# Decoder layer: the FFN by single tiles of 128 tokens held stationary, with h turned by DMA

**Trace summary.** How to read it: one execution, slowest core, us unless ns; L and a number is a source line. 1 busy time by engine, 2 the same in 40 slices (tenths; PEclk the granted TensorE clock), 3 DMA queues, 4 the chain that set the end, 5 groups by cost and what they waited for, 6 DMA issues and landing times.

```text
span 1286.8 us, 19995 instructions
## 1 busy us (share of the span) xinstructions
PE 1081.4 (84%) x7045; PEld 661.1 (51%) x7045; DVE 915.4 (71%) x1716; ACT 516.1 (40%) x695; POOL 122.2 (9%) x79
## 2 busy tenths in 40 slices
PE   1575999998698860799999779884899999999997
PEld 0473555554353320455554344332776777786774
DVE  3796778779889968687786988986555655646644
ACT  0436664664632102746556562210233233233321
POOL 0271000000000000000000000000603023112200
PEclk9787999999899985999999989997799999999999
DMA  9940000034025760000004313548212113111102
GB/s 269 387 174 1 2 1 1 1 99 164 11 76 200 262 232 7 1 1 1 1 1 147 115 52 112 199 172 310 82 51 109 80 74 130 65 65 65 65 34 98
DMA packets 48731, 126.08 MB, mean 98 GB/s; under 512 B 8640, under 2 KB 8640, under 8 KB 42308
## 3 DMA queue, kind: packets, MB, share of 16 engines
q1 hardware_dynamic: 28736, 72.88, 15.8%
q0 software_dynamic: 4384, 33.04, 6.6%
q10 hardware_dynamic: 15524, 19.05, 4.3%
HBM read 85.37 MB, written 39.59 MB: 97 GB/s over the span
## 4 chain that ended last, share of the span: by engine, by line
PE 51%; DVE 22%; issue 10%; ACT 8%; DMA 4%; ACTq 4%; DVEq 1%; SPq 0%
PE bank L832 15%; PE bank L741 11%; PE bank L727 10%; PE bank L774 7%; DVE arena L1055 3%; DMA arena<-in_ctx_dram 3%; ACT arena L525 3%; DVE arena L1122 2%; PE bank L712 2%; PE bank L823 2%; DVE arena L1327 2%; ACTq L443 2%; DVE arena L1170 1%; DVE arena L1174 1%; PE bank L840 1%
## 5 line engine op out<-in xcount | busy, mean ns | idle before, releaser
L774 PE MATMUL bank<-arena 128*128 128x512 bf16 x1024 | 232.4, 387 | 9.6 <-DVE arena L1170 9.6
L832 PE MATMUL bank<-arena 128*128 128x256 f16 (+1 forms) x1920 | 225.4, 274 | 1.1 <-ACT arena L604 0.4
L832 PEld LDWEIGHTS bank<-arena 128*128 128x128 f16 (+1 forms) x1920 | 191.8, 101 | 31.4 <-issue 9.3
L741 PE MATMUL bank<-arena 128*128 128x512 f16 x864 | 197.0, 379 | 9.8 <-DVE arena L1108 9.8
L727 PE MATMUL bank<-arena 128*128 128x512 f16 (+3 forms) x1152 | 197.6, 326 | 7.3 <-DVE arena L1089 6.2
L774 PEld LDWEIGHTS bank<-arena 128*128 128x128 bf16 x1024 | 99.8, 99 | 135.0 <-DVE arena L1170 15.2
L727 PEld LDWEIGHTS bank<-arena 128*128 128x128 f16 x1152 | 103.8, 98 | 98.1 <-DVE arena L1089 9.1
L741 PEld LDWEIGHTS bank<-arena 128*128 128x128 f16 x864 | 83.0, 98 | 106.8 <-DVE arena L1108 13.5
L1055 DVE BATCH_NORM_STATS2 arena<-arena 128x6 f32<-128x512 f32 x192 | 127.1, 689 | 8.8 <-issue 4.0
L525 ACT ACTIVATE arena<-arena 128x2048 f32<-128x2048 f32 x32 | 66.5, 2089 | 103.8 <-DVE arena L1055 62.8
L591 ACT ACTIVATE arena<-bank 128x512 f16<-128x512 f32 x64 | 38.1, 596 | 154.7 <-PE bank L823 98.0
(11 more groups left out here) (201 smaller groups left out, 1370.8 us busy)
## 6 DMA issues: line engine op xcount, KB each, us to landing
arena<-in_ctx_dram SPq DMA_DIRECT2D x32, 1024.0 KB, 5.2
arena<-x_spill POOLq DMA_DIRECT2D x16, 1024.0 KB, 6.9
out_dram<-arena SPq DMA_DIRECT2D x16, 1024.0 KB, 3.9
arena<-in_x_dram SPq DMA_DIRECT2D x6, 2048.0 KB, 15.8
x_spill<-arena ACTq DMA_DIRECT2D x6, 2048.0 KB, 7.3
arena<-in_L_ffn_Wu_dram SPq DMA_DIRECT2D x4, 1024.0 KB, 10.9
arena<-in_x_dram SPq DMA_DIRECT2D x4, 1024.0 KB, 12.1
wu_split<-arena POOLq DMA_DIRECT2D x4, 1024.0 KB, 12.2
```

Of the source, the lines that this page charges most:

```text
L741: last = nc.tensor.matmul(PO[t % 2], A[:, la, a:a + P], V[:, h % 2, s, lv, :], start=s == 0 and i == 0, stop=s == t and i == 2)
L774: last = nc.tensor.matmul(SB[t % 2], q1T[:, t, k, :], Q2[:, s % 2, k, :], start=k == 0, stop=k == KC - 1)
L832: last = nc.tensor.matmul(bank[0:m, 0:TG * P], w, hT[:, q, lh, k, :], start=k == 0 and i == 0, stop=k == KC - 1 and i == 2)
```

**Starting point.**

| | before |
|---|---|
| median of 3 runs | 1289.42 us |
| profiled execution, span | 1286.8 us |
| TensorE busy | 1081.4 us (84%) |
| VectorE busy | 915.4 us (71%) |
| ScalarE busy | 516.1 us (40%) |
| GpSimd busy | 122.2 us (9%) |
| mean DMA rate | 98 GB/s |

**Computes.**

```python
x = x + attn(layernorm(x))        # sigmoid attention, 4 heads, causal
x = x + xattn(layernorm(x), ctx)  # fake_quant(x) @ fake_quant(ctx), 1024x2048 @ 2048x2048
x = x + ffn(layernorm(x))

def ffn(h):                                             # HID 2048, BOT 64, RDIM 48, NSLOT 512, VB 128
    query = h @ Wq.T                                    # 2048 -> 64
    router = (query @ Wr.T) @ (aux_keys @ Wr.T).T / sqrt(RDIM) + log_rel
    top = top_k(router, 8)                              # of 512 slots
    w = softmax((query . aux_keys[top]) / sqrt(BOT) + log_rel[top])
    aux_out = (w @ aux_values[top]) @ Wvd.T @ Wvu.T
    learned = gelu(h @ Wu1.T + bu1) @ Wu2.T + bu2       # 2048 -> 512 -> 1
    u = clip(0.5 * log1p(var(h)) / mean(log1p(var(h))) + 2.5 * sigmoid(learned), 0, 5)
    gate = sigmoid(gate_w1 * clip((u - 0.5) / 1.5, 0, 1) + gate_bias)
    return h + where(gate < 0.05, 0, gate) * aux_out
```

**Modification.** The FFN goes by 16 single tiles, its loops written out. A tile of h^T is the stationary operand and the weights stream: 128 columns (query high and low parts side by side) and 64 columns for the query, 512 columns for the uncertainty products. All 32 query products of a tile come first, its 48 uncertainty products behind them, with one bias product from three bf16 parts of bu1. h is no longer transposed by TensorE: ScalarE cuts the high part from h before it is turned, GpSimd the low part, and two DMA transposes on SyncE's queue turn them. The learned row becomes a product with a row sum on VectorE instead of products on TensorE; the softmax's division moves into the gate. The final sum is written over Y, with six buffers for Y instead of four for Y and four for the result. Loads of Y move from GpSimd's queue to SyncE's, and begin when the last spill has landed. In the preparation the weights come laid out by depth, so that the transposes on TensorE go; ScalarE and VectorE cut 2048 columns at a time.

```diff
-TG = 2
-NG = B * NT // TG
+NTT = B * NT
+NY = 6
@@ SyncE
+            def load(n):
+                if n >= NY:
+                    sp.wait_ge(stored[n % NY], 16 * (n // NY))
+                sp.dma_start(Y[:, n % NY, :], x2_d[n]).then_inc(y_loaded[n % NY], 16)
+            def turn(n):
+                sp.wait_ge(hi_ready, n + 1)
+                if n >= 3:
+                    sp.wait_ge(u_ready, n - 2)
+                sp.dma_start_transpose(hT[:, n % 3, 0], hp[:, n % 2, 0, :]).then_inc(ht_landed[n % 3], 16)
+                sp.wait_ge(lo_ready, n + 1)
+                sp.dma_start_transpose(hT[:, n % 3, 1], hp[:, n % 2, 1, :]).then_inc(ht_landed[n % 3], 16)
+            for i in range(len(MOVES)):
+                sp.wait_ge(x2_stored[i], 16 * B + 1)
+            for n in range(4):
+                load(n)
+            turn(0)
+            turn(1)
+            for n in range(NTT + 2):
+                if n + 2 < NTT:
+                    turn(n + 2)
+                if n >= 2:
+                    store(n - 2)
+                if 1 <= n and n + 3 < NTT:
+                    load(n + 3)
@@ GpSimd
+            for n in range(NTT):
+                pool.wait_ge(hi_ready, n + 1)
+                if n >= 2:
+                    pool.wait_ge(ht_landed[(n - 2) % 3], 32 * ((n - 2) // 3 + 1))
+                pool.tensor_tensor(hp[:, n % 2, 1, :], hs[:, n % 2, :], hp[:, n % 2, 0, :], ALU.subtract)\
+                    .then_inc(lo_ready, 1)
+                pool.tensor_tensor(Y[:, n % NY, :], Y[:, n % NY, :], hs[:, n % 2, :], ALU.add).then_inc(yh_ready, 1)
@@ ScalarE, per tile
+            for n in range(NTT + 2):
+                if n < NTT:
+                    query_low(n)
+                if 1 <= n <= NTT:
+                    gate_out(n - 1)
+                    weights_over(n - 1)
+                if n + 2 < NTT:
+                    high(n + 2)
+                if n < NTT:
+                    query_out(n)
+                if 1 <= n <= NTT:
+                    low_high(n - 1)
+                if n < NTT:
+                    gelu(n)
+                    gate_in(n)
+                    expo(n)
@@ TensorE
+            def queries(n):
+                pe.wait_ge(ht_landed[n % 3], 32 * (n // 3 + 1))
...
+                for k in range(KC):
+                    nc.tensor.matmul(q[:, 0:2 * BOT], hT[:, n % 3, 0, k, :], WQT[:, k, :], start=k == 0, stop=False,
+                                     skip_group_check=True)
+                    last = nc.tensor.matmul(q[:, 0:BOT], hT[:, n % 3, 1, k, :], WQT[:, k, 0:BOT], start=False,
+                                            stop=k == KC - 1, skip_group_check=True)
+                last.then_inc(q_ready, 1)
+            def project(n, a, z):
+                if a == 0:
+                    if n >= 2:
+                        pe.wait_ge(gelu_ready, n - 1)
+                    nc.tensor.matmul(banks[n % 2], ones3[0:3, :], brow[0:3, :], start=True, stop=False)
+                for k in range(a, z):
+                    hi, lo = hT[:, n % 3, 0, k, :], hT[:, n % 3, 1, k, :]
+                    nc.tensor.matmul(banks[n % 2], hi, WT[:, 0, k, :], start=False, stop=False)
+                    nc.tensor.matmul(banks[n % 2], hi, WT[:, 1, k, :], start=False, stop=False)
+                    last = nc.tensor.matmul(banks[n % 2], lo, WT[:, 0, k, :], start=False, stop=k == KC - 1)
+                if z == KC:
+                    last.then_inc(u_ready, 1)
+            for n in range(NTT + 2):
+                if n < NTT:
+                    queries(n)
+                    project(n, 0, 4)
+                if n >= 2:
+                    finish(n - 2, 0, 2)
+                if n < NTT:
+                    project(n, 4, 8)
+                if 1 <= n <= NTT:
+                    turn_weights(n - 1)
+                if n >= 2:
+                    finish(n - 2, 2, 4)
+                if n < NTT:
+                    project(n, 8, 12)
+                    turn_query(n)
+                if 1 <= n <= NTT:
+                    low_values(n - 1)
+                if n < NTT:
+                    project(n, 12, KC)
+                    slot_scores(n)
@@ VectorE, per tile
+            for n in range(NTT + 2):
+                if n < NTT:
+                    add_query(n)
+                if n >= 2:
+                    finish(n - 2)
+                if n + 2 < NTT:
+                    normal_h(n + 2)
+                if 1 <= n <= NTT:
+                    gate_out(n - 1)
+                    low_low(n - 1)
+                if n < NTT:
+                    learned(n)
+                    choose(n)
+                    gate_middle(n)
@@ the preparation, ScalarE and VectorE
-                for i in range(4):
-                    q = 4 * blk + i
-                    act.wait_ge(quad_ready, q + 1)
...
+                nc.scalar.activation(dst, src, ACT.Copy, scale=scl3[:, kind:kind + 1]).then_inc(part_hi, 1)
...
-                    dve.wait_ge(quad_hi, q + 1)
-                    stt(lo, quad[q % 4][:, :, 0:w], scl3[:, kind:kind + 1], hi, ALU.mult, ALU.subtract)\
-                        .then_inc(quad_used, 1)
+                dve.wait_ge(part_hi, blk + 1)
+                stt(lo, src, scl3[:, kind:kind + 1], hi, ALU.mult, ALU.subtract).then_inc(part_lo, 1)
```

More of the change, by code:

```diff
@@ new lines, in decoder_kernel @@
+        w0 = W_KT
+        hp = view(w0, 2 * D, F16).rearrange("p (q l d) -> p q l d", q=2, l=2)
+        hT = view(w0 + 2 * D, 3 * D, F16).rearrange("p (q l k t) -> p q l k t", q=3, l=2, k=KC)
+        w0 += 5 * D
+        gl = view(w0, 2 * FU).rearrange("p (q f) -> p q f", q=2)
+        spare = view(w0 + 1024, FU)
+        wu2b = view(w0 + 1536, FU)
+        rep = view(w0 + 2048, NSLOT)
+        nsel = view(w0 + 2560, NSLOT)
+        am = view(w0 + 3072, 2 * NSLOT).rearrange("p (q n) -> p q n", q=2)
@@ L326, in _, with store @@
                           .then_inc(ctx_loaded[j % 2], 16)
[L328 to L338, removed]
+            def load(n):
[9 more added lines that the diff above has]
+                sp.dma_start_transpose(hT[:, n % 3, 1], hp[:, n % 2, 1, :]).then_inc(ht_landed[n % 3], 16)
+            def store(n):
+                sp.wait_ge(fin_used, 4 * n + 4)
+                sp.dma_start(out_r[n], Y[:, n % NY, :]).then_inc(stored[n % NY], 16)
+            for i in range(len(MOVES)):
[11 more added lines that the diff above has]
+                    load(n + 3)
+            for q in range(NY):
+                sp.wait_ge(stored[q], 16 * len(range(q, NTT, NY)))
         @block.gpsimd
@@ L481, in _ @@
-            value_map(SC - 1)
+                if blk < 4:
+                    dst, src = split[:, blk, 0, :], wu_in[blk]
+                elif blk == 4:
+                    dst, src = split_q[:, :, 0, :], wq_in.rearrange("p (k n) -> p k n", k=KC)
+                else:
+                    dst, src = split[:, 5, 0, :], wvu_in
+                kind = 0 if blk < 4 else blk - 3
+                nc.scalar.activation(dst, src, ACT.Copy, scale=scl3[:, kind:kind + 1]).then_inc(part_hi, 1)
+            for s in range(SC):
+                act.wait_ge(m1_ready, s + 1)
+                nc.scalar.activation(m1[:, s, :], banks[4 + s % 2][:, 0:VB], ACT.Copy).then_inc(m1_copied, 1)
@@ new lines, in query_low, with gelu @@
+            def query_low(n):
+                act.wait_ge(q_ready, n + 1)
+                if n >= 1:
+                    act.wait_ge(qs_ready, n)
+                nc.scalar.activation(qlo, banks[2 + n % 2][:, BOT:2 * BOT], ACT.Copy).then_inc(qlo_copied, 1)
+            def gelu(n):
+                act.wait_ge(u_ready, n + 1)
+                if n >= 2:
+                    act.wait_ge(lrn_ready, n - 1)
+                nc.scalar.activation(gl[:, n % 2, :], banks[n % 2], ACT.Gelu_apprx_tanh, scale=uns3[:, 0:1])\
+                    .then_inc(gelu_ready, 1)
@@ new lines, in gate_out, with gate_in, query_out @@
+            def gate_out(n):
+                act.wait_ge(z_ready, n + 1)
+                nc.scalar.activation(ge[:, 6:7], ge[:, 5:6], ACT.Tanh, scale=0.5).then_inc(e2_ready, 1)
+            def gate_in(n):
+                act.wait_ge(lrn_ready, n + 1)
+                if n == 0:
+                    act.wait_ge(small_in, 16 * N_SMALL)
+                nc.scalar.activation(ge[:, 0:1], lrn[:, n:n + 1], ACT.Tanh, scale=0.5, bias=hbu2).then_inc(e1_ready, 1)
+            def query_out(n):
+                act.wait_ge(q_turned, n + 1)
+                if n >= 1:
+                    act.wait_ge(sc_ready, n)
+                nc.scalar.activation(qT[0:BOT, :], banks[2 + n % 2][0:BOT, 2 * P:3 * P], ACT.Copy,
+                                     scale=uns3[0:BOT, 1:2]).then_inc(qT_ready, 1)
@@ new lines, in low_high, with expo @@
+            def low_high(n):
+                act.wait_ge(low_mm, n + 1)
+                if n >= 1:
+                    act.wait_ge(fin_ready, 4 * n)
```

(205 more changed lines are left out.)

449 lines of the change are left out of this document (135 added, 314 removed).

**Outcome.** The kernel now needs 4.1% less time.

The changed kernel takes 1237.8 us (median, 1237.5 to 1238.57) against 1289.03 us for the kernel before, now the median of 4 runs: ratio 0.9592, 95% interval 0.9571 to 0.9613. It is 51 us faster.

What follows compares the result with a forecast made beforehand. TensorE was taken to bound the FFN. From 1289 us: 60 less for the tiles, 9 more for the fill, 4 less for the tail, 5 less for preparation, 1229; plus 3 for order waits, 1232 us, range 1205 to 1290.

Steps and rivals of the forecast that it cites:

- The premise that TensorE bounds the FFN: In the FFN, TensorE was taken as the limit: busy 346.7 of 355.5 us, 22.2 us per tile of 128 tokens.
- Price of a tile: In the FFN after the change, a tile was to take about 18.5 us, so 16 tiles 296 instead of 355.5 us.
- the wait for the turned query's copy: In each FFN tile, TensorE was to wait 0.3 to 0.7 us for this copy.
- GpSimd's 9.3 us per tile do not bind.: In the FFN, GpSimd's two operations, 9.3 us per tile, were not to limit the pace.
- A longer fill of 9 us: Ahead of the first FFN product, load, normalization, cast, GpSimd's 4.6 us subtraction and two DMA transposes were to add about 9 us.
- A tail shorter by 4 us: At the kernel's end, the tail was to handle one tile and take 4 us less.
- Preparation: 5 us forecast: In the preparation, dropping TensorE's transposes and their round trips through the banks was to save 5 us.
- The strongest way to a slower kernel: On one queue, a tile's two DMA transposes over 11.3 us each would outlast the gains; at 13 us, kernel about 1350 us.
- the 3 us allowance: Over the whole kernel, 3 us were added to the summed forecast for order waits.

**Why the prediction was right, and where its terms were off.**

**Main cause.** The kernel is 51 us faster because a tile of 128 tokens costs TensorE less. TensorE paced the FFN before: in the steady loop it worked 22.3 of the 22.9 us of a tile. After the change it has 18.2 us of work in a tile of 19.9 us. These 3.0 us per tile, 16 times, are 49 us; the whole FFN stage became 47.5 us shorter. Putting 16 fp32 transposes per tile back on TensorE alone raised the kernel from 1237.8 to 1260.1 us; putting back only the learned row's small fp32 products raised it to 1257.7 us. So these two pieces of work are worth about 40 us. The third saving is read from the rows and was not isolated by a run: the query products with the tokens stationary take 1.4 us per tile, against half of 48 x 0.112 us, 2.7 us, before. Against the three stand 0.8 us per tile of new or dearer products on TensorE (the bias, the turned query, the values) and a wait that grew from 0.6 to 1.7 us. The forecast of 1232 us, in a range of 1205 to 1290 us, rested on the same cause, TensorE's work per tile, and came within 6 us.

**The premise that TensorE bounds the FFN.** The forecast took it from TensorE's busy time, 346.7 of 355.5 us, and from a chain of waits that runs through its products "almost without a gap". The busy time bears it; the chain does not. In a steady pair of tiles before the change the chain leaves TensorE for 13.6 of 45.9 us, through ScalarE's cut of h and VectorE's final sum, choice of slots and cut of h, while TensorE works on beside them. The chain of waits before the change, start us, us, what (L591 and L1275 cut h, L823 are TensorE's transposes of h):

```profile
1111.59 0.61 ACT arena L591
...
1124.46 0.69 DVE arena L1275
1125.20 0.66 PE bank L823 x4
```

**Price of a tile: 18.5 us forecast, 19.9 us measured.** TensorE's own work was priced well (18.2 us forecast, 18.2 measured; the query products came out at 0.044 instead of 0.056 us each, the values at 1.13 instead of 0.9 us; the 0.6 us for turning weights and query, for which the rows named show no line, came out at about 0.7). The step that was mis-sized is the wait for the turned query's copy, set at 0.3 to 0.7 us; it is 1.7 us. The copy stands in ScalarE's order behind the cast of the tile after next, which waits for VectorE's normalization, which waits for the final product's last slice. With the copy moved ahead of the cast a tile took 19.1 us and the kernel 1229.3 us. With VectorE's weighted row sum replaced by a plain one as well (which leaves out its multiplication, so the result is another) a tile took 18.67 us and the kernel 1223.3 us, near the forecast price of a tile. Over the stage the forecast also counted 16 full tiles. The first two turns of the loop, without a final product in them, took 14.4 and 17.4 us, so the stage came to 307.9 us against 296 forecast and not to 16 x 19.9 = 318 us; that part of the agreement is luck.

**"GpSimd's 9.3 us per tile do not bind."** Its own time was not the limit (8.6 us of 19.9), but the step overlooked what its instructions do to VectorE's. The weighted row sum of 512 columns took 4.3 us beside GpSimd's addition and 0.70 us without. In the changed kernel this is off the path: replacing it alone by a plain row sum moved the time only from 1237.8 to 1236.65 us. With ScalarE's copy moved ahead of its cast, the held-up instructions came onto the path, the row sum with 1.9 us and a compare with 3.2 us instead of 0.43. The Trainium skill, SBUF — State Buffer, "Who interferes with whom", says that a VectorE instruction with two inputs in SBUF contends with a GpSimd instruction that reads SBUF, that one in a two-port mode does so too, that whoever issues first keeps the shared ports for its whole instruction while the other is blocked, and that on trn2 a reduction never contends. The trace agrees: the two-input row sum, started behind GpSimd's addition, ended 0.6 us behind it; the plain reduction in its place took 0.686 us beside the same addition.

**A longer fill of 9 us: it was 1 us.** The forecast added the load behind the last spill, the cast, GpSimd's subtraction and the DMA transposes as new serial steps. They are there, at about the price: from the end of the last spill to the first FFN product it is 21.9 us, against 11.9 us before. What the forecast had wrong is the spill itself, taken as unchanged at 14.4 us; it fell to 5.3 us, because no loads run beside it. With the loads moved ahead of the last spill again, the spill took 14.4 us, the way from the last cross-attention product to the first FFN product grew by 5.5 us, and the kernel was 4 to 7 us slower. So the late loads are a gain, and the forecast charged them as a loss.

**A tail shorter by 4 us: it was not.** From the end of the last projection to the end both kernels take about 20 us. The forecast counted only that one tile is left instead of two. But before the change the scores of the last tiles stood ahead of the last projections, and the choice of slots ran beside these; after it the scores come behind the projections, and from 1216.03 to 1222.05 us the chain goes through ScalarE and VectorE alone (L611 is the GELU, L1282 the compare in the choice of slots, L863 turns the weights, L873 is the final product):

```profile
1216.03 0.70 ACT arena L611
...
1219.28 0.44 DVE arena L1282
...
1222.05 0.90 PE bank L863 x4
1222.95 2.61 PE bank L873 x6
```

TensorE stood idle for the last 3.0 us of that stretch. Behind it its granted clock was 0.50, the level of 1.2 GHz, from 1222.9 to 1225.6 us, and six 128 x 512 products took 0.435 us each, against 0.216 in the steady loop.

**Preparation: 5 us forecast.** TensorE's first attention work came 3.2 us earlier; the 1.2 us of the attention and cross-attention stages are scatter, as the runs with the same code there differ by up to 6 us. VectorE's low parts of the weights take 12.6 us in a row and still stand on the chain. No run isolated this part.

**The strongest way to a slower kernel** was a DMA transpose of over 11.3 us. Each lands in 4.3 us (median), and about 17 us ahead of its use.

The misses partly cancel, which is luck: the stage and its tail gave 13.5 us less than forecast (47.5 against 61 with the 3 us allowance), the fill cost 8 us less.

**What to carry to other kernels.**

Once the pacing engine's work is priced from rows, price its waits by walking each producer's own instruction order: here a copy of 0.35 us cost TensorE 1.7 us, by its place in ScalarE's order and not by its length. Work moved to GpSimd held up instructions of VectorE, and that was free only while those had slack; a reordering that removed one wait put them on the path, and relieving the first of them passed the hold-up on to the next. A load issued early can lengthen the transfer that the next stage truly waits for; look at what lands last when both are in flight. And compare a steady tile with a steady tile: averages over a stage hide the short tiles at its start.

**What the runs showed that was not expected.**

- A DMA transpose of a 128 x 2048 f16 tile from SBUF to SBUF landed in 4.3 us and occupied SyncE's queue for 1.9 us (both medians; the first one 5.0 us of the queue).
- The last spill of 1 MB took 5.3 us without loads beside it and 14.4 us beside four loads of 1 MB, issued from a different queue.
- GpSimd's first subtraction of the FFN started at 899.46 us, 5.1 us after ScalarE's first cast ended (894.41 us), though it waits for nothing else that the profile shows; it is on the chain of the fill. With the loads early it started at 908.09 us, again some 5 us behind its input. No run isolated why.
